# A transformer tower of two images in flight: products opened on the high part, and a new order of stages

**Profile.** How to read it: one execution, slowest core, us unless ns; L and a number is a source line. 1 busy time by engine, 2 the same in 40 slices (tenths; PEclk the granted TensorE clock), 3 DMA queues, 4 the chain that set the end, 5 groups by cost and what they waited for, 6 DMA issues and landing times.

```text
span 3005.7 us, 64321 instructions
## 1 busy us (share of the span) xinstructions
PE 2790.3 (93%) x23190; PEld 2588.1 (86%) x23190; DVE 1950.7 (65%) x4840; ACT 1390.8 (46%) x2902; POOL 555.8 (18%) x1002
## 2 busy tenths in 40 slices
PE   5699999999999999999999999999999999999868
PEld 4688988988898889888988988898889889888756
DVE  4466666676667666776676666667666766776534
ACT  1245444445554444445454545554544455454421
POOL 1112122112111211212122112121211211121000
PEclk9799999999999999999999999999999999999978
DMA  4322221222222122222221222222123222221230
GB/s 116 113 62 87 92 69 66 88 90 69 80 92 90 60 72 92 82 73 84 90 72 61 92 90 68 80 92 90 60 73 92 75 74 90 91 69 61 73 99 9
DMA packets 101374, 238.85 MB, mean 79 GB/s; under 512 B 24950, under 2 KB 78471, under 8 KB 90316
## 3 DMA queue, kind: packets, MB, share of 16 engines
q1 hardware_dynamic: 101324, 238.18, 26.1%
HBM read 164.70 MB, written 13.82 MB: 59 GB/s over the span
## 4 chain that ended last, share of the span: by engine, by line
PE 70%; DVE 20%; issue 4%; POOL 3%; ACT 1%; DMA 1%; SPq 1%; DVEq 0%; POOLq 0%; ACTq 0%
PE banks L675 41%; PE banks L721 17%; DVE inv L1116 7%; PE banks L833 5%; DVE stats L999 2%; DVE sums L1114 2%; DVE hx L1012 2%; PE banks L701 2%; POOL rstd L611 1%; DVE hx L1089 1%; PE banks L851 1%; PE banks L740 1%; POOL hx L620 1%; DVE xnT L1037 1%; DVE headT L1118 1%
## 5 line engine op out<-in xcount | busy, mean ns | idle before, releaser
L609 POOL TENSOR_TENSOR var_eps<-moments,eps 99x2 f32<-99x2 f32 x256 | 49.8, 195 | 2235.8 <-DVE moments L1004 2235.8
L1105 DVE TENSOR_REDUCE nmax<-banks 99x4 f32<-99x788 f32 x384 | 363.0, 975 | 138.6 <-PE banks L833 138.4
L1288 ACT ACTIVATE probs_rest<-banks 99x396 f32<-99x396 f32 x512 | 228.3, 500 | 158.4 <-PE banks L851 150.4
L851 PE MATMUL banks<-q_stack,shared 128*99 128x198 f32 x1536 | 256.8, 278 | 30.1 <-ACT probs_first L1288 26.8
L675 PE MATMUL banks<-tok_wT,xT 128*99 128x192 f32 x1536 | 273.3, 329 | 1.9 <-ACT xT L1244 1.9
L1116 DVE RECIPROCAL inv<-sums 128x198 f32<-128x198 f32 x192 | 267.2, 1392 | 6.6
L721 PE MATMUL banks<-fc_wT,hidT 128*99 128x192 f32 x1536 | 270.5, 326 | 0.0
L721 PE MATMUL banks<-w_sb,hidT 128*99 128x192 f32 x1536 | 270.3, 326 | 0.0
L851 PEld LDWEIGHTS banks<-q_stack,shared 128*99 128x99 f32 x1536 | 181.5, 165 | 102.2 <-ACT probs_rest L1288 49.0
L675 PEld LDWEIGHTS banks<-tok_wT,xT 128*99 128x99 f32 x1536 | 244.0, 168 | 3.0 <-DVE xT L1022 2.3
L675 PE MATMUL banks<-tokT,fc_wT 128*128 128x198 f32 x1920 | 241.1, 279 | 1.3 <-DVE tokT L1037 1.2
(11 more groups left out here) (192 smaller groups left out, 5330.6 us busy)
## 6 DMA issues: line engine op xcount, KB each, us to landing
shared<-w_split SPq DMA_DIRECT2D x64, 1152.0 KB
xin<-in_x_dram SPq DMA_DIRECT2D x32, 1176.0 KB
w_sb<-in_L_ffn_W_dram SPq DMA_DIRECT2D x64, 576.0 KB, 5.6
q_stack<-hi SPq DMA_DIRECT2D x128, 148.5 KB, 2.5
shared<-hi SPq DMA_DIRECT2D x128, 148.5 KB, 2.5
q_stack<-low SPq DMA_DIRECT2D x64, 148.5 KB, 2.4
shared<-low SPq DMA_DIRECT2D x64, 148.5 KB, 2.5
out_dram<-hx SPq DMA_DIRECT2D x64, 73.5 KB
```

What stands on the lines that cost most here:

```text
L851: last = t_.matmul(b[s % 2][0:R, kt * SP_:(kt + 1) * SP_], k_stack[p][:, s, kt * R:(kt + 1) * R], q_stack[p][:, s, :], start=True, stop=True)
L1105: v.tensor_reduce(nmax1[p][:, :, 2 * j:2 * j + 2].rearrange("p t h -> p h t"), src, AX, ALU.max, negate=True).then_inc(nmax1_ready[p], 1)
L1288: s_.activation(ring(p, s).rearrange("p k s -> p (k s)"), b[s % 2][0:R, 0:T * SP_], ACT.Exp).then_inc(p1_ready[p], 1)
```

**Starting point.**

| what | value |
|---|---|
| median of 3 runs (range) | 3008.16 us (3006.33 to 3010.86) |
| profiled execution, its time / its span | 3007.5 us / 3005.7 us |
| granted TensorE clock, mean | 0.951 of full speed |
| TensorE matmul busy (x23190) | 2790.3 us, 93% |
| TensorE weight load busy | 2588.1 us, 86% |
| VectorE busy | 1950.7 us, 65% |
| ScalarE busy | 1390.8 us, 46% |
| GpSimd busy | 555.8 us, 18% |
| share of the chain that ended last: TensorE / VectorE / issue / GpSimd | 70% / 20% / 4% / 3% |

**Computes.**

```python
h = tokens(x)                                                   # patches @ W + b, class token, + pos
h = h + softmax(q @ k.T / sqrt(192)) @ v                        # of layernorm(h), one head of 192
h = h + top_expert_ffn(layernorm(h))                            # mean over tokens picks 1 of 3 experts, gelu, times its score
h = h + proj(attention(layernorm(h), heads=12, head_dim=16)) + b
h = h + ffn(layernorm(h))                                       # gelu, 768 hidden; 6 class rows by routed "atoms"
```

**Change tried.** In products of split operands the five pairs are reordered, so that the three that need only the high part come first; TensorE awaits `xn_high` ahead of the first and the low part ahead of the fourth matmul of a stage's first group. Two banks of PSUM are exchanged. In the list, `att0` and `att1` stand ahead of `stat2`, `x0` ahead of `proj`, and `load` behind `tok1`. The second image starts 28 stages behind instead of 30, and the merge string is new. The order around the attention stages of the second image becomes, with A the first and B the second image:

```diff
--- before.py
+++ after.py
@@ -60,15 +60,15 @@
 AHEAD = ["x0", "x1", "tok0", "tok1", "stat1", "norm1", "turn1", "q0", "v0", "s0", "p0", "o0", "stat2", "norm2", "turn2", "route", "load"]
 TWO_AHEAD = ["x0", "x1", "tok0", "tok1"]
 FLOW = ("""hid0_0 hid0_1 hid0_2 out0_0 out0_1 stat3 norm3 turn3 stat1 norm1 qk1_0 qk1_1 v1 turn1 q0 v0 max0
-        max1 max2 max3 max4 max5 maxT s0 p0 o0 stat2 att0 norm2 att1 att2 att3 turn2 att4 att5 att6 att7
-        att8 att9 att10 att11 att12 att13 route proj x0 x1 stat4 norm4 tok0 load turn4 tok1 hid1_0 hid1_1
+        max1 max2 max3 max4 max5 maxT s0 p0 o0 att0 att1 stat2 norm2 att2 att3 turn2 att4 att5 att6 att7
+        att8 att9 att10 att11 att12 att13 route x0 proj x1 stat4 norm4 tok0 turn4 tok1 load hid1_0 hid1_1
         hid1_2 out1_0 out1_1""")
 STAGES = [(n[:3], int(n[3:])) if n[:3] in ("att", "max") and n != "maxT" else n for n in FLOW.split()]
-B_FIRST = 30
-MERGE = ("aaabrbabaabbbabbbbbabbabaaaababbbbbbaabbaabbbaarbaabaabbarbaaabaabrabraaaaraabaa"
-         "aaabababbbarbabaabbaabaabababbababbababbbbb")
+B_FIRST = 28
+MERGE = ("aaabarbbrbbababbbabbbbbaabaraababbbbabbaabbbbaabbaabaabaabbabaabaaababaaaaabaaar"
+         "aarbrbaaarbbbbaabaabbaabbaaababbababbababbb")
 def merged_order():
@@ -104,8 +104,8 @@
 FIRST = first_order()
 TOK_BANK = 2
 HEADS_BANK = [2, 3, 2]
-TURN_BANK = {1: 0, 2: 3, 3: 1, 4: 0}
-HIDDEN_BANK = [[1, 2, 0], [0, 1, 2]]
+TURN_BANK = {1: 0, 2: 3, 3: 0, 4: 0}
+HIDDEN_BANK = [[1, 2, 0], [1, 0, 2]]
 def vit_kernel(nc, x, tok_w, tok_b, cls_tok, pos, attn_w, wg, w1, b1, w2, b2, w_qkv, w_proj, b_proj,
@@ -679,10 +679,24 @@
-                return [(x(0, 0), w(0)), (x(0, 0), w(1)), (x(1, 0), w(0)), (x(0, 1), w(2)), (x(1, 1), w(2))]
+                return [(x(0, 0), w(0)), (x(0, 0), w(1)), (x(0, 1), w(2)), (x(1, 0), w(0)), (x(1, 1), w(2))]
             def weighted(dst, w, x):
-                return accumulate(dst, [(b, a) for a, b in products(lambda part, k: x[:, part, k, :], w)])
+                return accumulate(dst, weighted_pairs(w, x))
+            def weighted_pairs(w, x):
+                return [(b, a) for a, b in products(lambda part, k: x[:, part, k, :], w)]
+            def high_then_low(p, count, groups):
+                pe.wait_ge(xn_high[p], count)
+                for g, (dst, pairs) in enumerate(groups):
+                    for j, (a, b) in enumerate(pairs):
+                        if g == 0 and j == 3:
+                            pe.wait_ge(xnT_ready[p], count)
+                        last = t_.matmul(dst, a, b, start=(j == 0), stop=(j == len(pairs) - 1))
+                return last
             def tokens(p, t=None, xT=xnT):
                 lo, end = (0, SP_) if t is None else (t * R, (t + 1) * R)
                 return lambda part, k: xT[p][:, part, k, lo:end]
@@ -702,16 +716,15 @@
                                             xn[p][:, t, k * 128:(k + 1) * 128], ident[0:R, 0:R])
                 last.then_inc(xn_turned[p], 1)
-            def values(p, it, b, w, xT):
-                for t in range(T):
-                    last = accumulate(b[0:R, t * D:(t + 1) * D], products(tokens(p, t, xT), columns(w)))
-                last.then_inc(v_done[p], 1)
-
-            def hidden(p, n, j, chunk):
-                for c in (2 * j, 2 * j + 1):
-                    last = weighted(bank[p][HIDDEN_BANK[n][j]][:, (c % 2) * SP_:(c % 2 + 1) * SP_], chunk(c),
-                                    (xnT, tokT)[n][p])
-                last.then_inc(hid_done[p], 1)
+            def values(p, n, it, b, w, xT):
+                high_then_low(p, norm_count(n, it), [(b[0:R, t * D:(t + 1) * D], products(tokens(p, t, xT), columns(w)))
+                                                     for t in range(T)]).then_inc(v_done[p], 1)
+            def hidden(p, it, n, j, chunk):
+                high_then_low(p, norm_count(4, it) if n else norm_count(2, it),
+                              [(bank[p][HIDDEN_BANK[n][j]][:, (c % 2) * SP_:(c % 2 + 1) * SP_],
+                                weighted_pairs(chunk(c), (xnT, tokT)[n][p])) for c in (2 * j, 2 * j + 1)]
+                              ).then_inc(hid_done[p], 1)
             def hid_out(p, it, n, t, w, pair):
                 b = bank[p][3]
@@ -752,18 +765,16 @@
                     n = int(name[4])
                     turn_tokens(p, it, n, b[TURN_BANK[n]])
                 elif name == "q0":
-                    pe.wait_ge(xnT_ready[p], norm_count(1, it))
                     if not isinstance(it, int) or it:
                         pe.wait_ge(v_ready[p], 2 * it)
-                    for m in range(2):
-                        last = weighted(b[3][:, m * SP_:(m + 1) * SP_], columns(qk_fold, slice(m * 128, (m + 1) * 128)),
-                                        tokT[p])
-                    last.then_inc(g_done[p], 1)
+                    high_then_low(p, norm_count(1, it),
+                                  [(b[3][:, m * SP_:(m + 1) * SP_],
+                                    weighted_pairs(columns(qk_fold, slice(m * 128, (m + 1) * 128)), tokT[p]))
+                                   for m in range(2)]).then_inc(g_done[p], 1)
                 elif name == "v0":
-                    pe.wait_ge(xnT_ready[p], norm_count(1, it))
                     if not isinstance(it, int) or it:
                         pe.wait_ge(low_ready[p], 2 * it - 1)
-                    values(p, it, b[1], attn_wv, tokT)
+                    values(p, 1, it, b[1], attn_wv, tokT)
                 elif name == "s0":
                     pe.wait_ge(g_ready[p], it + 1)
                     for t in range(T):
@@ -797,7 +808,7 @@
                         pe.wait_ge(tok_ready[p], 2)
                     if name == "hid0_0":
                         pe.wait_ge(w1_loaded[p], 48 * it + 48)
-                    hidden(p, 0, int(name[5]), lambda c: columns(w1_sb[p], slice(c * 128, (c + 1) * 128)))
+                    hidden(p, it, 0, int(name[5]), lambda c: columns(w1_sb[p], slice(c * 128, (c + 1) * 128)))
                 elif name[:4] == "out0":
                     if name == "out0_0":
                         pe.wait_ge(experts_loaded[p], 16 * it + 16)
@@ -807,15 +818,13 @@
                             pe.wait_ge(out_ready[p], it)
                     hid_out(p, it, 0, int(name[5]), w2_sb[p], b2_pair[p][:])
                 elif name in ("qk1_0", "qk1_1"):
-                    pe.wait_ge(xnT_ready[p], norm_count(3, it))
                     j = int(name[4])
-                    for e in (2 * j, 2 * j + 1):
-                        last = weighted(b[1 + j][0:KC, (e % 2) * SP_:(e % 2 + 1) * SP_],
-                                        columns(qk_wT, slice(e * KC, (e + 1) * KC)), xnT[p])
-                    last.then_inc(qk_done[p], 1)
+                    high_then_low(p, norm_count(3, it),
+                                  [(b[1 + j][0:KC, (e % 2) * SP_:(e % 2 + 1) * SP_],
+                                    weighted_pairs(columns(qk_wT, slice(e * KC, (e + 1) * KC)), xnT[p]))
+                                   for e in (2 * j, 2 * j + 1)]).then_inc(qk_done[p], 1)
                 elif name == "v1":
-                    pe.wait_ge(xnT_ready[p], norm_count(3, it))
-                    values(p, it, b[3], v_wT, xnT)
+                    values(p, 3, it, b[3], v_wT, xnT)
                 elif name[0] == "max":
                     j = name[1]
                     if j == 0:
@@ -874,10 +883,9 @@
                                            for gr in range(GROUPS)] + [(ones_pair[:], bias_pair[:, 0, :])])
                     last.then_inc(proj_done[p], 1)
                 elif name[:4] == "hid1":
-                    pe.wait_ge(xnT_ready[p], norm_count(4, it))
                     if name == "hid1_2" and not (isinstance(it, int) and it >= PAIRS - 2):
                         pe.wait_ge(tok_ready[p], it + 3)
-                    hidden(p, 1, int(name[5]), lambda c: columns(fc1_wT, slice(c * 128, (c + 1) * 128)))
+                    hidden(p, it, 1, int(name[5]), lambda c: columns(fc1_wT, slice(c * 128, (c + 1) * 128)))
                 elif name[:4] == "out1":
                     if name == "out1_0" and not (isinstance(it, int) and it == PAIRS - 1):
                         pe.wait_ge(logit_ready[p], it + 2)
```

**After the run.** Faster: a run takes 1.7% less time than it did.

| what | before | after |
|---|---|---|
| median | 3007.24 us (4 runs of the same chip) | 2952.00 us (2950.23 to 2958.09) |
| ratio | 1 | 0.9825, 95% interval 0.9805 to 0.9846 |
| profiled execution, time / span | 3007.5 / 3005.7 us | 2958.1 / 2956.3 us |
| granted TensorE clock, mean | 0.951 | 0.964 |
| 29 iterations of the loop | 2510.2 us, 86.6 each | 2459.4 us, 84.8 each |

The change is faster by 55 us between the medians (1.75% by the ratio), 30 us more than the 25 us that I forecast, and outside my range. The iterations are counted from one image's transpose of the maxima to the next of the same image; the trace keeps the granted clock as a list of stretches with their level. The cost of a stretch is the sum, over its matmuls, of the time from one start to the next, less the median of the same succession at the full clock.

A forecast was written before the change was run, and what follows sets the result against it. TensorE was taken as the bound, busy 259.06 of 270.00 us. Waits -35, clock -22 and a new stall +24 gave -33 us, taken as -25 us for reopened waits: 2983 us, range 2958 to 3014 us.

The forecast's parts named there:

- The waits on the low parts: Waits for tokT (4.1 us) and xnT (2.1 us) over the whole run, covered by three matmuls: about -6 us.
- The route wait of the second image: Route's wait on headT, covered by moving route behind both qk1 stages of the first image: -20 us.
- one new stall of 0.75 us per pair of images: Among the rearranged norm, turn3 and attention stages, with one more wait per product: +24 us.
- Waits on xT: proj, now between x0 and x1, should cover the 8.5 us of these waits.
- the whole forecast for waits: Waits saved, -35 us, against one new stall per pair of images, +24 us: -11 us.
- The clock: Twenty qk1 matmuls behind route's gap, 3.47 against 2.10 us; closing the gap spares half of the time: -22 us.
- The last 8 us: Step from the summed -33 us to -25 us: part of the covered waits reopens on the next dependency.
- The way to the slower side: VectorE and ScalarE serve rearranged stages later, two 0.75 us stalls per iteration, no clock gain: +13 us, 3021 us; slower 0.19.

**Why the prediction was off: the clock, not the waits.**

The main cause of the measured 1.75% is TensorE's clock. The 29 iterations of the loop became 50.8 us shorter. TensorE was at its 1.2 GHz level for 167.2 us before and for 78.5 us after; what its matmuls lost there fell from 72.2 to 35.1 us, by 37.1 us, and TensorE's idle time fell by 10.0 us. Added work shows that the clock costs about this much: useless matmuls put into TensorE's idle time ahead of route (the product that picks the expert), in the old order, went with a full clock in the whole loop, and the kernel became 35 us faster. And when idle time, loss by the clock and added matmuls are taken off, between 2322 and 2336 us of the loop are left in all ten kernels that ran, whose loops differ by 89 us.

- **The waits on the low parts, forecast at -6 us.** These 6.2 us lie wholly in the start and the end of the run; in the loop there were none to save. With the low part awaited ahead of the first matmul, as before, but in the new order, the kernel took 2969.64 us, 17.6 us more than the change, since the new order puts a product close behind its transposition and waits there. In the old order awaiting the low part later gave 12 us, of which 9 us are clock in the loop; idle time there did not fall.
- **The route wait of the second image, forecast at -20 us.** Its wait on headT, the normalised heads, did go: 23.6 us, as the 17.8 us left in the old order with that product moved show. But the first image's, which I had left as it was, grew from 0.49 to 0.73 us, so all waits on headT fell by 16.4 us. A new wait of 0.78 us, 21.5 us in all, came within qk1, the query and key product of the second layer, ahead of the low part. I had booked one new stall of 0.75 us per pair of images, +24 us, so this pair of terms came out at +5 instead of +4 us. Waits on xT fell by 8.1 us (forecast 8.5 us). In the loop these terms come to about -4 us and the idle time fell by 10.0 us; that the whole forecast for waits, -11 us, is near it is in part luck, since its -6 us lie outside the loop, and the waits on probs_rest, which fell from 7.3 to 1.3 us, were not in it. The late engine at route is VectorE, busy for 6.52 of 6.80 us; in the old order, moving that one product behind qk1 only turned a 0.75 us wait into one of 1.23 us.
- **The clock, forecast at -22 us: the step that failed.** It measured 37 us in the loop, and the reason given, the one closed gap at route, was wrong. With the second image's route put back behind its last attention stage in the new order, the kernel took 2958.58 us against the change's 2952.00, with nearly the same low clock (81.9 against 78.5 us). I took one group of twenty qk1 matmuls, 3.47 us against 2.10 us, as what that gap costs per pair of images, 44 us in all, and assumed that half would be spared. The price per stretch was about right. But the low clock cost 72 us in the loop, at both images' routes and in stretches that were often twice as long; that half of it went, 37 of 72 us, was a guess that came true.
- **The last 8 us**, taken off for covered waits that reopen, had no row behind it. Without it and with the clock at its measured size the sum would be -11 - 37 = -48 us, 2960 us.
- **The way to the slower side**, two new stalls per iteration and nothing from the clock, did not occur; its 3021 us also lay outside the range that I gave.

How the new order halves the low clock is settled only in part. Shown: the amount behind the same waits depends on how the iterations fall in time. Half a microsecond of matmuls per iteration at a busy place of the old kernel raised the low clock from 167 to 225 us and made the kernel 38 us slower, of which some 14 us are the matmuls themselves; 1.3 us of them lowered it to 34 us and made the kernel 11 us faster, with the waits at route untouched. So an order that shortens the iteration from 86.6 to 84.8 us may change it too. Whether this, or where exactly its waits lie, is what the new order did was not separated.

The trace before the change has two waits of 0.63 and 0.75 us, 2 us apart, ahead of qk1, and the clock was at the 1.2 GHz level behind them in 27 of the 29 iterations. On such short gaps the Trainium skill, "TensorE: Matmul & The Clock Gate", section "A second HAM failure mode: psum-queue depth-cycling", describes a kernel whose brief idle times between groups of matmuls made the clock go back and forth. The trace agrees in that waits this short were followed by the lower level; but with route put back in the new order the clock was full behind waits of 0.63 and 0.76 us in the iteration shown.

**What to carry to other kernels.**

On a kernel that keeps TensorE over 90% busy, add up the time at the lower clock and what its matmuls lost, and set it beside the idle time: here it was 72 against 109 us, and the change won 37 us of the one and 10 us of the other. A reordering that only moves a wait can still be worth something if the clock behind it changes, but that gain is not a property of the stage that was moved. Before giving a small change credit (or blame), insert a little useless work at a busy place and see how far that alone moves the time, here by -11 and +38 us. If a wait cannot be removed, filling it with matmuls into a free bank can pay: 8 of 64 columns at two waits gave 35 us. How much of that is the filled wait and how much the shifted iteration was not separated.

**What the runs showed of the hardware.**

- Nearly the same idle time, with the same waits at route, was followed by very different amounts of low clock: 167, 225 and 34 us in 2400 us, for 109, 105 and 113 us of idle time in the loop. With 126 and 136 us of idle time, in the two kernels that wait 1.23 us in one piece ahead of qk1, it was only 48 and 61 us.
- Every stretch of low clock in the loop, in nine kernels, began within 1.2 us of the end of a wait of TensorE of 0.4 us or more, at two places of the iteration. With both routes filled there was none.
- With the wait at the second image's route filled, low clock went from 129 us to none there, and rose from 37 to 68 us at the first image's, with nothing changed there.
- A microsecond at the 1.2 GHz level cost 0.41 to 0.45 us in all of these kernels: 25.2 of 61.4, 97.1 of 225.3, 35.1 of 78.5.
